# Waiting for each round of rows before the next eight gathers are issued, in the attention stage of a graph network kernel

### Which function is being tuned?

```python
x = h @ W                                   # 6250 x 64
el = x @ Wl.T                               # 6250 x 4
er = x @ Wr.T
e = el[src] + er[dst]
e = jnp.exp(jax.nn.leaky_relu(e, negative_slope=0.2))
rowsum = jax.ops.segment_sum(e, src, num_segments=N)
w = e / jnp.maximum(rowsum, EPS)[src]
heads = [jax.ops.segment_sum(w[:, hd:hd + 1] * x[dst], src, num_segments=N) for hd in range(H)]
```

### What does the change do?

Before Pool issues the gathers of round r, it now also waits until all 128 completions of round r-1 have come, on that round's own semaphore. Nothing else is altered; the wait has the form of the one in the convolution stages.

```diff
                 h = r % DEEP
                 if r >= DEEP:
                     pool.wait_ge(m_made, r - DEEP + 1)
+                if r >= 1:
+                    pool.wait_ge(got[(r - 1) % DEEP], ((r - 1) // DEEP + 1) * 16 * RING)
                 for k in range(RING):
                     t = r * RING + k
                     pool.indirect_dma_start(msg[:, h * RING + k, :], None, m.attn_table,
```

### What does the profiler show before the change?

The page is one execution under the profiler, slowest core; times in us unless marked ns, Lnnn a source line. Parts: engine busy times, 40 slices in busy tenths (PEclk is TensorE's granted clock), DMA queues, the critical chain, the costliest instruction groups (busy, mean ns, idle before and its releaser), DMA issues. The chain is left out here.

```text
span 6714.5 us, 79417 instructions
## 1 busy us (share of the span) xinstructions
PE 3383.9 (50%) x13479; PEld 2440.5 (36%) x13480; DVE 2820.2 (42%) x7047; ACT 1933.5 (29%) x4744; POOL 3594.0 (54%) x3729
## 2 busy tenths in 40 slices
PE   3445545544636555655832355216666661308991
PEld 0133333333524444443621344214444440305661
DVE  4644444422324444443432225365555556611223
ACT  0132222222323333333310121025555551102331
POOL 0056666665766666665667677637777770050005
PEclk9577777776967777777876678658888875559996
DMA  2132222223123333333210111101111120342114
GB/s 68 51 100 84 84 83 85 84 86 70 39 61 90 90 88 90 89 91 83 38 18 1 20 30 30 11 13 27 27 27 27 27 26 2 121 147 82 55 56 123
DMA packets 280598, 407.39 MB, mean 61 GB/s; under 512 B 93991, under 2 KB 197765, under 8 KB 280262
## 3 DMA queue, kind: packets, MB, share of 16 engines
q0 software_dynamic: 142720, 275.10, 17.7%
q1 hardware_dynamic: 137798, 131.50, 6.3%
HBM read 323.82 MB, written 81.61 MB: 60 GB/s over the span
## 5 line engine op out<-in xcount | busy, mean ns | idle before, releaser
L1070 PE MATMUL conv_ps<-conv_msg,conv_S 128*128 128x256 f32 x3328 | 1226.9, 547 | 1227.9 <-DMA conv_msg<-relu_xn_table,GI 657.8
L1070 PEld LDWEIGHTS conv_ps<-conv_msg,conv_S 128*128 128x128 f32 x3328 | 930.5, 289 | 1551.6 <-issue 1350.9
L1043 DVE TENSOR_TENSOR ACC<-ACC,conv_ps 128x256 f32 x1664 | 701.2, 421 | 1452.0 <-PE conv_ps L1070 1351.1
L994 POOL DMA_INDIRECT conv_msg<-relu_xn_table,GI x832 | 792.6, 953 | 702.9 <-DMA conv_msg<-relu_xn_table,GI 267.2
L994 POOL DMA_INDIRECT conv_msg<-conv_table,GI x832 | 786.6, 945 | 515.1 <-DMA conv_msg<-conv_table,GI 273.4
L1761 POOL DMA_INDIRECT gat_msg<-attn_table,GI x832 | 824.7, 991 | 267.0 <-issue 253.2
L1014 ACT ACTIVATE conv_S<-iota_row,LOC 128x128 f32<-128x128 f32 x1664 | 507.9, 388 | 1024.4 <-PE conv_ps L1070 936.0
L1814 PE MATMUL gat_ps<-gat_M,gat_S 128*128 128x260 f32 x1664 | 599.0, 509 | 375.3 <-DVE ACC L1868 225.9
L1814 PEld LDWEIGHTS gat_ps<-gat_M,gat_S 128*128 128x128 f32 x1664 | 378.2, 246 | 519.0 <-issue 463.3
L2406 POOL DMA_INDIRECT combine_y<-expert_out,combine_at x98 | 94.1, 960 | 576.3 <-ACTq L2394 559.0
L818 POOL DMA_INDIRECT edges_by_src<-mlp_lanes_pay,mlp_lanes_idx x288 | 342.0, 1188 | 109.7 <-issue 76.7
(11 more groups left out here) (388 smaller groups left out, 5228.2 us busy)
## 6 DMA issues: line engine op xcount, KB each, us to landing
expert_in<-router_zrow SPq DMA_DIRECT2D x53, 256.0 KB
experts_xe<-expert_in SPq DMA_DIRECT2D x106, 128.0 KB
expert_out<-experts_y SPq DMA_DIRECT2D x106, 128.0 KB, 1.7
conv_msg<-relu_xn_table,GI POOLq DMA_INDIRECT x832, 2.7
conv_msg<-conv_table,GI POOLq DMA_INDIRECT x832, 2.7
gat_msg<-attn_table,GI POOLq DMA_INDIRECT x832
relu_xn_table<-norm_rx SPq DMA_DIRECT2D x49, 128.0 KB, 1.7
xnT<-norm_xt SPq DMA_DIRECT2D x49, 128.0 KB
```

Source lines behind the costliest of these rows:

```text
L994: pool.indirect_dma_start(msg[:, h * RING + k, :], None, table, bass.IndirectOffsetOnAxis(ap=m.GI[:, t:t + 1], axis=0)).then_inc(got[h], 16)
L1043: nc.vector.tensor_tensor(acc, acc, ps[k % NB][:, 0:D], ALU.add).then_inc(added, 1)
L1070: nc.tensor.matmul(ps[k % NB][:, 0:D], S[:, h % 2, k, :], msg[:, h * RING + k, :], start=True, stop=True).then_inc(summed, 1)
```

### What were the times without the change?

| | |
|---|---|
| time, median of 3 runs | 6722.43 us (6721.2 to 6723.29) |
| the profiled execution's own time | 6716.76 us |
| its span | 6714.5 us |
| Pool busy | 3594.0 us (54%) |
| VectorE (DVE) busy | 2820.2 us (42%) |
| TensorE (PE) matmuls busy | 3383.9 us (50%) |
| attention gathers, Pool, 832 | 824.7 us busy, 267.0 us idle before them |
| convolution gathers, Pool, 832 each | 792.6 and 786.6 us busy, 702.9 and 515.1 us idle before them |

### What was expected?

The prediction took Pool's chain of gathers to bound the attention stage; +237 us of waits, -39 us of stretch and -5 us at the end made about +195 us, so 6918 us, range 6880 to 6955.

### What happened to the run time?

Run time went up by 3.1%.

The changed kernel took 6928.38 us (median of 8 runs, 6924.57 to 6933.08) against 6720.76 us before (median of 8, 6717.17 to 6723.29). The ratio is 1.0309 with a 95% interval of 1.0298 to 1.0321: 208 us slower, inside the predicted range and 10 us from the predicted time. The profiled execution took 6926.51 us, with a span of 6924.5 us.

What follows compares the result with a forecast made beforehand.

Steps and rivals of the forecast that it cites:

- Pool is the bound of the stage: Attention stage: Pool's gathers set the pace, about 10.4 us a round, so any added wait lengthens the stage fully.
- VectorE and TensorE stay hidden: Attention stage: with about 6.5 us of work in a round, both engines add no time.
- The price of one wait: Ahead of attention rounds: 2.6 us borrowed from the convolution gathers, less 0.3 us of issue, 103 times: +237 us.
- the shorter rows: Attention gathers: rows of 272 bytes against 1024 were expected to save little, as the time is mostly latency.
- landing time: Between attention rounds: the wait puts the landing of a round's last gather into Pool's chain, 103 times.
- The stretched gather of each round: Attention rounds: the first gather's stretch, mean 991 against 945 ns, should go once the queue drains: -39 us.
- the backlog: Attention gathers' queue: taken as undrained before the change, with late landings; draining it each round should end the stretch.
- The end of the stage: After the last attention gather: its round should land in 5 us or so instead of about 12: -5 us.
- the predicted 195 us: Whole kernel: net slowdown from added waits, less the vanished stretch and the earlier last landing: about +195 us.

Runs made afterwards that it cites:

- the version that took 62 us off Pool's idle time: Changed kernel with the wait for M moved before the last round's eighth gather, apart from the wait for landed rows: 6909.39 us, ratio 1.0266.

### Why was the prediction right?

The kernel became 208 us slower (6720.76 to 6928.38 us). The main cause is that Pool, whose chain of gathers sets the pace of the attention stage, now stands still for the landing of each round's last gather, 103 times: idle time ahead of the attention gathers that ended with a DMA came to 239.7 us, 2.33 us each, where 0.30 us of issue stood before. Of a wait, 1.50 us is landing, from the end of the last gather to the last of the round's completions. That it is the landing, and neither the wait as such nor the emptied queue, three kernels showed. With the same wait asking for the rows of two rounds back the time was that of the kernel before (6738.32 against 6738.48 us on one chip). With the wait moved behind the first gather of a round, so that one gather is always in flight, 59.9 us of loss remained, and 0.54 us of wait stood behind the 1.24 us of that gather: 1.78 us together, as long as a wait in the changed kernel's rounds 1 to 3. With a second drain in each round the loss was 338 us, and Pool waited as long for four gathers as for eight.

Point by point:

- Pool is the bound of the stage, and VectorE and TensorE stay hidden: right. Pool's stage grew by 213.5 us (idle 267.0 to 487.9 us, busy 824.7 to 817.3 us), the whole kernel by 208, and VectorE just waited longer for the rows, 618.6 instead of 396.2 us.
- The price of one wait was taken from the convolution gathers, 2.6 us less 0.3 us of issue, 237 us in all. It was 29 us too high (+208 us of waits, 239.7 less 103 x 0.31). The forecast expected the shorter rows, 272 bytes against 1024, to save little; the median wait, in rounds 4 to 100 of either stage, is about 0.3 us shorter here (2.26 us against 2.55 and 2.59), which is about the whole difference.
- The wait was called landing time throughout, and only part of it is. With one wait on the held gather it is 1.7 to 1.8 us, whether four or eight gathers are in the batch: 1.50 us to the last completion and 0.26 us to the gather's start. Another 0.5 us comes from the second wait, the older one for VectorE's products `M` of four rounds back, though it was met long ago: in the 100 rounds that have both, the wait for the rows is an instruction of its own, and the gather starts 0.76 us after the completion. With the two waits put on different gathers it starts 0.26 us after it again, and the waits fell from 242.9 to 191.9 us. The 208 us are then 103 x (1.76 - 0.30) = 150 us of landing and start, 100 x 0.5 = 50 us for the second wait, and some 8 us from the last three waits, of 3.34, 5.86 and 5.89 us. The convolution gathers carry two waits as well: their own timeline shows 2.02 to 2.07 us ahead of rounds 1 to 3 and about 2.55 us from round 4 on. So the borrowed price included the 0.5 us without its being known.
- The stretched gather of each round should have gone with the backlog, -39 us. This step failed. The mean gather fell only from 991 to 982 ns, -7 us. The stretch is not the queue's: a gather that Pool starts while VectorE multiplies two SBUF tiles is held and ends 0.82 us after the multiply, 126 times in the changed kernel. With the multiplies cut to an eighth of their rows, no gather took over 962 ns, and the kernel lost 176 us against the one before instead of 208. The forecast also took the stretched gather for the first of its round; before the change it is the fifth in 92 of 102 cases, which alone would have spoken against an emptied queue as the cure.
- There was no backlog in the middle of the stage to begin with. Before the change, a round's last gather ended at 4903.09 us and VectorE read its rows at 4904.69, 1.6 us later:

```profile
4902.15 0.94 POOL L1761 DMA_INDIRECT gat_msg<-attn_table,GI  x1 [0.30 <-issue]
...
4904.69 0.26 DVE L1881 TENSOR_REDUCE gat_zz<-gat_pel 128x32 f32<-128x96 f32 x1 [3.95 <-DMA gat_msg<-attn_table,GI]
```

- The end of the stage: a saving of 5 us was forecast, without a row for it, and it was 6.8. Before, the last gather ended at 5545.86 us and its rows were read at 5557.81, 11.95 us later. After the change the distance is 5.1 us:

```profile
5763.05 0.95 POOL L1763 DMA_INDIRECT gat_msg<-attn_table,GI  x1 [0.30 <-issue]
5769.14 0.26 DVE L1883 TENSOR_REDUCE gat_zz<-gat_pel 128x32 f32<-128x96 f32 x1 [9.67 <-DMA gat_msg<-attn_table,GI]
```

The stretch that stayed (+32 us against the forecast) was made up for by waits that were cheaper than borrowed (208 instead of 237 us, -29 us), and the predicted 195 us (its terms add up to 193) lay 13 us below the measured 208 in the end. That these two misses cancelled is luck. The remainder, 12.6 us, is a term that the forecast did not have: eight long gaps of issue. The rows it borrowed its price from had shown them, as the 237.2 us of issue of the second convolution are 15 us more than 728 x 0.305 us. In the first convolution, before the change:

```profile
1128.15 0.94 POOL L994 DMA_INDIRECT conv_msg<-relu_xn_table,GI  x1 [2.54 <-DMA conv_msg<-relu_xn_table,GI]
1130.98 0.94 POOL L994 DMA_INDIRECT conv_msg<-relu_xn_table,GI  x1 [1.88 <-issue]
```


The Trainium skill bears on the landing and on the stretched gathers. The Trainium skill's page "DMA: Bandwidth & Descriptors", section "Anatomy of one DMA — SWDGE (gpsimd) path", gives a fixed cost of about 2.0 us to each such DMA and puts most of it down to the confirmation that the last byte has landed. This case agrees with the order of size: 1.50 us from the end of a round's last gather on Pool, or 2.44 us from its start, to its last completion, and the same for a batch of four. The Trainium skill's page "SBUF — State Buffer", section "Who interferes with whom", says that a VectorE instruction with two SBUF inputs contends with a GpSimd instruction that reads SBUF, and that the later one waits until the first is through. The 126 held gathers agree, with 0.82 us from the multiply's end to the gather's. The same section of the Trainium skill infers that a VectorE `tensor_tensor` does not hold up the making of descriptors; for these gathers, which read their row numbers from SBUF, the measurement differs.

### What carries over to other kernels?

When one engine issues DMAs back to back and its chain sets the pace, a wait for the last batch costs that batch's whole landing time in each round (here 1.46 us: 1.50 us of landing and 0.26 us to the next gather's start, less 0.30 us of issue), and a wait for the batch before it costs nothing: keep one batch in flight. A wait that really holds should be the only one on its instruction, as a second one, long met, cost 0.5 us more here. It was the wait for the rows, written second, that became an instruction of its own; whether the order of the two matters was not tried. And a Pool gather that is issued during a two-input SBUF operation of VectorE is held to its end, so a gain in Pool's chain can be given back by a new alignment: the version that took 62 us off Pool's idle time won only 29 of them.

### What did the runs show that was not expected?

The second wait on a held gather: with a second drain in each round the idle time is 1.76 us ahead of the gather with one wait and 2.29 us ahead of the one with two, in one and the same kernel, turn by turn.

Eight long gaps. In the changed kernel the second gather of every twelfth round comes 1.88 us after the first instead of 0.30, eight times at a distance of 96 gathers, 8 x 1.58 = 12.6 us in all. The attention stages of the kernel before and of the one that waits for two rounds back have none. But both convolution stages of the kernel before, where Pool waits in each round, have eight gaps of 1.88 us in the same rounds (14, 26 and so on to 98). The kernels with a second drain and with short multiplies have them too, and with the wait behind the first gather the held second gather of these rounds waits 1.82 to 1.96 us. With the two waits on different gathers, the gaps are 0.45 us. So they appear only in stages where Pool is really held in each round; what makes them is open. They are the second largest difference in Pool's idle time.

The last 26 or so slot tiles land slowly. The stretches of the changed kernel, with TensorE's granted clock, the DMA share and GB/s as the last three columns:

```profile
5200.00:5700.00 500.00, 286.96 (x1288) 215.36 (x1289) 239.20 (x607) 235.32 (x481) 317.06 (x323) 0.74 0.13 23
5700.00:5790.00 90.00, 44.03 (x178) 32.29 (x176) 42.47 (x109) 22.54 (x43) 36.59 (x37) 0.74 0.36 15
```

At the end the DMA engines are busy nearly three times as much and move less. The slot tiles there are the padding behind the last edges; that their rows are few and the same is a likely reason, but was not tried.

TensorE's clock was lower after the change: between 4900 and 5200 us the granted clock was 0.82 before, that is 65% of the time at 2.4 GHz and the rest at 1.2 GHz, and 0.74 after, with 49% at 2.4 GHz. TensorE's matmuls were busy for 64% of that stretch before and 56% after; that this is the cause was not tested. The 1664 matmuls of line 1816 (1814 before) took 546 ns on average instead of 509. No idle time of Pool in this stage ended with TensorE or VectorE, so it did not show in the time.
